# A graph attention kernel: three groups turned before they are centred, and their node sum moved from TensorE to VectorE

### What is the reference?

```python
def _L0_gnn_ref(x, adj, W, a):
    h = x @ W.T
    a1, a2 = (a[:F_OUT], a[F_OUT:])
    s_i = h @ a1
    s_j = h @ a2
    e = jax.nn.leaky_relu(s_i[:, None] + s_j[None, :], negative_slope=0.2)
    att = jnp.where(adj > 0, e, jnp.asarray(NEG_INF, dtype=e.dtype))
    att = jax.nn.softmax(att, axis=1)
    h_prime = att @ h
    return h_prime
...
def _L1_gnn_ref(adjacency, inputs, attention_projection, W, b):
    adj = adjacency.astype(attention_projection.dtype)
    x = attention_projection * adj @ inputs
    x = jax.nn.relu(x @ W + b)
    return x
h = jnp.maximum(_layernorm(x, axis=-1), 0.0)
x = x + _L0_gnn_ref(h, adj, L0_gnn_W, L0_gnn_a)
h = jnp.maximum(_layernorm(x, axis=-1), 0.0)
x = x + _L1_gnn_ref(adj, h, adj, L1_gnn_W, L1_gnn_b)
return x
```

### Which lines change?

- Groups 0 to 2 are turned by TensorE as they came, uncentred (`turn_whole_x`), each tile as soon as it is there. A product of the negated means with the identity is then added in the same bank (`take_means`), and ScalarE takes relu while it copies the bank to `hT`. Groups 3 to 7 are centred first, as before.
- `hT` holds six groups and not three; TensorE sums the nodes over tiles 12 to 31 only. The sum over tiles 0 to 11 is made by VectorE from `hT` and a row of rs on all partitions (`rs_row`), which goes through `s_dram` like the scores, after the first score row has arrived. `nsum` is added to `sumT`, and the product that makes `lone` moves to between group 0 and group 1 of TensorE.
- Chunk 1 of group 0 is parted as chunk 0 was: all products with `pos` first, then all with `neg`. `low_of_f(0)` follows `high_of_f(0)` tile by tile. Group 1 leaves the loop of TensorE so that its last bank can wait for `lone_made`.
- The 14 products of ones by ones at TensorE's beginning (`WARM`) are gone.

```diff
-SUMS = (8, 16, NJ)
+SUMS = (16, 24, NJ)
 LATE = (NJ - NT * NB) // 4
 AHEAD = 3
-WARM = 14
...
+        HELD = 2 * NT
+        hT = work[:, 0:HELD * IG]
+        products = work[:, HELD * IG:HELD * IG + QB * F]
+        rs_row = hc[:, 0:NT * IG]
...
+                if k == 0:
+                    sp.wait_ge(rs_squared, 1)
+                    sp.wait_ge(row_here, 16)
+                    for q in range(P // 32):
+                        sp.dma_start(rows[q][0:NT * NB, :],
+                                     rs_squares[q * 32:q * 32 + NT * NB, :]).then_inc(rs_sent, 16)
+                    sp.wait_ge(rs_sent, 16 * (P // 32))
+                    sp.dma_start(rs_row[:, :],
+                                 s_dram[0:NT * NB * P].partition_broadcast(P)).then_inc(rs_here, 16)
...
-            for q in range(XQ):
-                act.wait_ge(nm_made, q + 1)
-                for j in range(q * QB, (q + 1) * QB):
+            def centre(g):
+                act.wait_ge(nm_made, g // 2 + 1)
+                for j in range(g * NB, (g + 1) * NB):
                     ins = a(hc[:, j * F:(j + 1) * F], x[:, j * F:(j + 1) * F], ACT.Relu, bias=nm[:, j:j + 1])
-                    if j % NB == NB - 1:
-                        ins.then_inc(hc_made, 1)
-                if q == 0:
-                    act.wait_ge(wa_summed, 1)
-                    a(wa[:, :], aux[3][:, 0:2 * F + 2], ACT.Copy).then_inc(wa_made, 1)
-                    act.wait_ge(ht_turned, 1)
-                    a(hT[:, 0:IG], acc[0][:, :], ACT.Copy).then_inc(ht_by_act, 1)
-                if q == 2:
-                    act.wait_ge(si_turned, 1)
-                    a(s_turned[0:NB, :], acc[3][0:NB, 0:P], ACT.Copy).then_inc(s_turned_made, 1)
+                ins.then_inc(hc_made, 1)
+
+            def centred_turned(g):
+                act.wait_ge(x_centred, g + 1)
+                a(hT[:, turned_at(g):turned_at(g) + IG], turned_bank(g)[:, :], ACT.Relu).then_inc(ht_by_act, 1)
+
+            act.wait_ge(wa_summed, 1)
+            a(wa[:, :], aux[3][:, 0:2 * F + 2], ACT.Copy).then_inc(wa_made, 1)
+            centred_turned(0)
+            centred_turned(1)
+            centre(3)
+            centred_turned(2)
+            centre(4)
+            centre(5)
+            act.wait_ge(si_turned, 1)
+            a(s_turned[0:NB, :], acc[3][0:NB, 0:P], ACT.Copy).then_inc(s_turned_made, 1)
+            centre(6)
+            centre(7)
...
+                    if m == 0 and j < NB - 1:
+                        last.then_inc(first_high, 1)
...
-            keys(0, 1, end=2)
+            keys(0, 1, end=1)
...
-            turned_x(1)
             dve.wait_ge(cols_summed, 1)
             dve.wait_ge(x_devs, 1)
             dve.wait_ge(consts, 5)
             scores_of(0).then_inc(si_made, 1)
-            turned_x(2)
...
+            split_pos(0, 0, 0)
             dve.wait_ge(rsc_made, 1)
             dve.wait_ge(f_made, 2)
             dv.tensor_tensor(Gs[:, :].rearrange("p (k j) -> p k j", k=2), Fs[:, :].rearrange("p (k j) -> p k j", k=2),
                             rsc[:, :].unsqueeze(1).to_broadcast([P, 2, NJ]), ALU.mult).then_inc(g_made, 1)
-            split_pos(0, 0, 0)
...
+            dv.transpose(rs_squares[:, :], rs[:, :]).then_inc(rs_squared, 1)
...
-            dve.wait_ge(lone_summed, 1)
-            dv.tensor_copy(lone[:, 0:F], aux[3][:, 0:F]).then_inc(lone_made, 1)
             dve.wait_ge(row_here, 16)
             keys(1, 0, NCH)
+            dve.wait_ge(rs_here, 16)
+            for g in range(NT):
+                if g:
+                    dve.wait_ge(nodes_scaled, g)
+                dv.tensor_tensor_reduce(out=tt[:, 0:IG], in0=hT[:, turned_at(g):turned_at(g) + IG],
+                                        in1=rs_row[:, g * IG:(g + 1) * IG], scale=1.0, scalar=0.0, op0=ALU.mult,
+                                        op1=ALU.add, accum_out=nsum[:, g:g + 1]).then_inc(nodes_scaled, 1)
+            dve.wait_ge(nodes_scaled, NT)
+            for g in range(NT):
+                dve.wait_ge(sum_here, g + 1)
+                dv.tensor_scalar(sumT[:, :], sumT[:, :], nsum[:, g:g + 1], None, ALU.add).then_inc(sum_here, 1)
 
             def group(g, late=False):
                 t = g * NCH
                 gather(g - 1, [0], paired)
                 gather(g - 1, [1], paired)
                 gather(g - 1, [2, 3], paired)
+                if not paired:
+                    dve.wait_ge(lone_summed, 1)
+                    dv.tensor_copy(lone[:, 0:F], aux[3][:, 0:F]).then_inc(lone_made, 1)
                 split(g, 1, t + 1, late)
...
-                              start=(j == 0), stop=(j == NJ - 1), skip_group_check=True)
+                              start=(j == NT * NB), stop=(j == NJ - 1), skip_group_check=True)
                 if hi == NJ:
                     last.then_inc(nodes_summed, 1)
 
-            pe.wait_ge(consts, 2)
-            for _ in range(WARM):
-                mm(aux[1][:, 0:P], ones[:, :], ones[:, :], start=True, stop=True, skip_group_check=True)
+            def turn_whole_x(g):
+                pe.wait_ge(x_here[g], 16)
+                for b in range(NB):
+                    j = g * NB + b
+                    mm(turned_bank(g)[:, b * P:(b + 1) * P], x[:, j * F:(j + 1) * F], ident[:, :],
+                       start=(b == 0), stop=False, is_transpose=True, skip_group_check=True)
+
+            def take_means(g):
+                pe.wait_ge(nm_made, g // 2 + 1)
+                for b in range(NB):
+                    j = g * NB + b
+                    last = mm(turned_bank(g)[:, b * P:(b + 1) * P], nm[:, j:j + 1].to_broadcast([P, P]), ident[:, :],
+                              start=False, stop=(b == NB - 1), skip_group_check=True)
+                last.then_inc(x_centred, 1)
...
+            pe.wait_ge(ident_made, 1)
+            for g in range(NT):
+                turn_whole_x(g)
             pe.wait_ge(a_spread, 2)
...
-            pe.wait_ge(ident_made, 1)
-            turn_x(0)
-            turn_x(1)
+            take_means(0)
+            take_means(1)
             pe.wait_ge(wa_made, 1)
             pe.wait_ge(ht_by_act, 1)
             cols(0)
+            take_means(2)
+            pe.wait_ge(ht_by_act, 2)
+            cols(1)
             pe.wait_ge(w0t_here, 16)
             project_x(0)
-            turn_x(2)
             pe.wait_ge(si_made, 1)
             nc.tensor.transpose(acc[3][0:NB, 0:P], s_cols[:, 0:NB], ident[:, :]).then_inc(si_turned, 1)
-            pe.wait_ge(ht_by_dve, 1)
-            cols(1)
-            pe.wait_ge(x_devs, 1)
-            sum_nodes(0, SUMS[0])
+            pe.wait_ge(ht_by_act, 3)
+            cols(2)
+            pe.wait_ge(hc_made, 1)
+            pe.wait_ge(x_devs, 2)
+            sum_nodes(NT * NB, SUMS[0])
             pe.wait_ge(s_turned_made, 1)
             first_row()
             project_x(1)
-            pe.wait_ge(ht_by_dve, 2)
-            pe.wait_ge(cols_read, 1)
-            cols(2)
-            pe.wait_ge(x_devs, 2)
+            pe.wait_ge(x_devs, 3)
+            pe.wait_ge(hc_made, 3)
             sum_nodes(SUMS[0], SUMS[1])
 
             pe.wait_ge(smax_made, 1)
             mm(aux[2][:, 0:P], ones[:, :], tt[:, 0:P], start=True, stop=True,
                skip_group_check=True).then_inc(smax_spread, 1)
-            pe.wait_ge(hc_made, NG)
+            pe.wait_ge(hc_made, NG - NT)
             pe.wait_ge(x_devs, XQ)
             sum_nodes(SUMS[1], SUMS[2])
-            turn_x(AHEAD)
             pe.wait_ge(less_max, 1)
             project_x(2)
+            turn_x(AHEAD)
 
...
+                    if isinstance(t, int) and t == NCH and b == NB - 1:
+                        pe.wait_ge(lone_made, 1)
...
-            first_chunk()
+            parted_chunk(0)
             turn_x(AHEAD + 1)
-            pe.wait_ge(ht_by_act, 2)
+            pe.wait_ge(ht_by_act, NT + 1)
             project_x(AHEAD)
             for c in range(1, NCH):
-                chunk(0, c, c)
+                if c == 1:
+                    parted_chunk(c)
+                else:
+                    chunk(0, c, c)
                 if c + AHEAD + 1 < NG:
                     turn_x(c + AHEAD + 1)
                 if c + AHEAD < NG:
-                    pe.wait_ge(ht_by_dve, c + 2)
+                    pe.wait_ge(ht_by_dve, c)
                     project_x(c + AHEAD)
-                if c == NG - AHEAD:
-                    pe.wait_ge(ht_by_dve, NG - 2)
-                    mm(aux[3][:, 0:F], sumT[:, :], w0t[:, :], start=True, stop=True,
-                       skip_group_check=True).then_inc(lone_summed, 1)
+            pe.wait_ge(sum_here, NT + 1)
+            mm(aux[3][:, 0:F], sumT[:, :], w0t[:, :], start=True, stop=True,
+               skip_group_check=True).then_inc(lone_summed, 1)
+            for c in range(NCH):
+                chunk(1, c, NCH + c)
             pe.wait_ge(w_here, 32)
-            pe.wait_ge(lone_made, 1)
-            with pe.Fori(1, NG) as g:
```

(94 more changed lines are left out.)

### Where does the old version spend its time?

One profiled execution on the slowest core, in us unless ns is written; L12 is line 12 of the kernel. 1 busy time (PEld: TensorE's weight loads), 2 busy tenths in 40 slices (PEclk: granted clock), 3 DMA queues, 4 the chain that ended last, 5 costly groups with the idle time before them and its releaser, 6 DMA issues.

```text
span 380.6 us, 8102 instructions
## 1 busy us (share of the span) xinstructions
PE 375.1 (99%) x3111; PEld 293.7 (77%) x3111; DVE 230.2 (60%) x739; ACT 196.5 (52%) x435; POOL 53.1 (14%) x97
## 2 busy tenths in 40 slices
PE   7999999999999999999999999999999999999996
PEld 7999999888888888888888888885445555454496
DVE  5989998998778778778768768757101110110112
ACT  4999796677677677686686686642201000000000
POOL 3821110032040030010120120111310000000000
PEclk9999999999999999999999999999999999999999
DMA  7799999809999679402967964000899950000000
GB/s 248 65 107 142 113 108 108 87 2 186 110 108 108 70 69 109 42 1 16 94 59 73 90 61 49 0 0 0 83 111 105 132 97 0 29 28 0 30 29 28
DMA packets 9567, 27.57 MB, mean 72 GB/s; under 512 B 1352, under 2 KB 2248, under 8 KB 9416
## 3 DMA queue, kind: packets, MB, share of 16 engines
q0 software_dynamic: 5760, 20.97, 54.5%
q1 hardware_dynamic: 3496, 6.24, 5.0%
q10 hardware_dynamic: 288, 0.07, 0.1%
HBM read 88.08 MB, written 2.11 MB: 237 GB/s over the span
## 4 chain that ended last, share of the span: by engine, by line
PE 97%; DMA 1%; ACT 1%; DVE 1%; issue 0%; SPq 0%; POOL 0%
PE acc L926 29%; PE aux L1003 29%; PE aux L929 26%; PE acc L986 2%; PE aux L858 2%; PE aux L823 2%; PE acc L934 2%; PE acc L932 2%; DMA x<-x_dram 1%; PE aux L865 1%; ACT M L380 1%; PE aux L849 1%; PE acc L954 0%; PE acc L945 0%; PE acc L871 0%; DVE st L516 0%
## 5 line engine op out<-in xcount | busy, mean ns | idle before, releaser
L926 PE MATMUL acc<-XAB,pos 128*128 128x258 f16 x1008 | 223.3, 273 | 0.1
L929 PE MATMUL aux<-XAB,neg 128*128 128x258 f16 x896 | 197.7, 272 | 0.0
L398 ACT ACTIVATE key<-s_row,bsj 128x512 fp8e4<-128x512 f32 x192 | 123.6, 718 | 29.2 <-DVE neg L633 28.9
L926 PEld LDWEIGHTS acc<-XAB,pos 128*128 128x128 fp8e4 x1008 | 97.7, 97 | 13.9 <-issue 1.7
L929 PEld LDWEIGHTS aux<-XAB,neg 128*128 128x128 fp8e4 x896 | 87.1, 97 | 11.4
L1003 PE MATMUL aux<-M,h 128*128 128x512 fp8e4 x384 | 83.9, 379 | 0.0
L1003 PEld LDWEIGHTS aux<-M,h 128*128 128x128 f16 x384 | 37.6, 98 | 44.0
L804 DVE TENSOR_TENSOR tt<-acc,b 128x128 f32<-128x128 f32 x32 | 7.3, 285 | 94.1 <-PE acc L986 94.1
L626 DVE TENSOR_TENSOR pos<-M,key 128x512 uint32<-128x512 uint32 x64 | 44.1, 690 | 23.7 <-PE aux L929 17.2
L495 ACT ACTIVATE uT<-aux 128x512 f32<-128x512 f32 (+2 forms) x10 | 5.1, 512 | 102.9 <-PE aux L1003 95.6
L633 DVE TENSOR_TENSOR neg<-M,pos 128x512 uint32<-128x512 uint32 x64 | 44.3, 692 | 2.2
(11 more groups left out here) (108 smaller groups left out, 291.0 us busy)
## 6 DMA issues: line engine op xcount, KB each, us to landing
M<-adj_dram POOLq DMA_DIRECT2D x32, 512.0 KB, 14.6
XAB<-adj_dram POOLq DMA_DIRECT2D x8, 512.0 KB, 20.0
x<-x_dram SPq DMA_DIRECT2D x8, 256.0 KB, 4.8
out_dram<-x SPq DMA_DIRECT2D x7, 256.0 KB, 2.0
s_row<-s_dram SPq DMA_DIRECT2D x1, 1280.0 KB, 8.8
s_row<-s_dram SPq DMA_DIRECT2D x1, 512.0 KB, 11.6
out_dram<-x SPq DMA_DIRECT2D x1, 128.0 KB, 1.8
out_dram<-x SPq DMA_DIRECT2D x2, 64.0 KB, 1.6
```

What stands on the lines that cost most here:

```text
L398: last = a(key[:, o + k * IG:o + (k + 1) * IG].bitcast(F8), s_row[:, g * IG:(g + 1) * IG], ACT.Relu, bias=bsj[:, j:j + 1], scale=BIG, satu ...
L926: mm(acc[b][:, 0:2 * W], dp, XA[:, j, :, :].rearrange("p k w -> p (k w)"), start=first, stop=end, skip_group_check=True)
L929: last = mm(aux[b][:, 0:2 * W], dn, XB[:, j, :, :].rearrange("p k w -> p (k w)"), start=first, stop=end, skip_group_check=True)
```

### How long did it take before?

| | us |
|---|---|
| median of 3 runs | 382.48 |
| the profiled execution | 382.43 |
| its span in the trace | 380.6 |
| TensorE busy | 375.1 (99%) |
| VectorE busy | 230.2 (60%) |
| ScalarE busy | 196.5 (52%) |
| GpSimd busy | 53.1 (14%) |
| DMA engines, 20 to 70 us | a share of 1.00 to 1.07 in each stretch of 5 us |

### What was predicted before the run?

TensorE was taken to bound the kernel; the late rs row would move group 1's start from 61.3 to near 67.5 us, and nothing behind gives time back: plus 6.2 us, so 388.6 us, range 383.0 to 392.0.

### Faster or slower?

Slower: a run takes 1.3% more time than it did.

The changed kernel takes 388.47 us, the median of 4 runs (387.38 to 389.67), against 382.60 us before (4 runs, 382.44 to 383.95): ratio 1.0134, 95% interval 1.0084 to 1.0183. It is slower by 5.9 us. The profiled executions have spans of 380.6 us before and 386.0 us after.

A forecast was written before the change was run, and what follows sets the result against it.

The forecast's parts named there:

- a wrong starting point: At TensorE's group 1: the forecast counted its delay from a start today at 61.3 us.
- Main cause: Ahead of group 1: VectorE waits for the rs row's second DRAM trip, behind the score row's; plus 6.2 us.
- The landing: Return of the rs row through DRAM: near 62 us, after 39 us, about 9 us writes, 13 to 17 us load.
- VectorE behind the landing: Before group 1: reductions and additions 2.7 us, then keys, masks and first gather 2.6 us; start near 67.5 us.
- The early gain: Group 0: first column product near 8.3 us, not 9.97; first chunk, at 25.20 us today, 2 to 3 us earlier.
- TensorE leaves the early gain as idle time: Before group 1: TensorE idles away the 2 to 3 us gained early; nothing behind gives time back.
- The strongest other way: Second trip meets emptier queues, lands before 55 us; 1.5 to 2.5 us gain stays, 380.5 us; chance of faster 0.17.

### Why was the prediction right?

The predicted time was 388.6 us and the measured one 388.47 us. The cause was named rightly, but that the two numbers agree so closely is luck: two terms of the sum were off against each other. Group 1 of TensorE began 3.5 us earlier than forecast, and a slow clock of 2.2 us and 0.5 us from a wrong starting point were not counted: 6.2 - 3.5 + 2.2 + 0.5 is the 5.4 us between the profiled spans.

- **Main cause, right.** The cause named was that the row of rs makes a second trip through DRAM behind the first, beside adjacency loads that keep the DMA engines full, and that VectorE waits for it ahead of group 1. In the trace both trips stand in the chain one behind the other, VectorE waits 3.56 us, and TensorE stands idle for 4.2 us between group 0 and group 1. With the two trips side by side and the same work on every engine, the kernel took 383.25 us and not 388.47 us: 5.2 of the 5.9 us.
- **The landing, mis-sized.** The prediction put it near 62 us, by 39 us for the first trip, 9 us for the writes, and 13 to 17 us for 768 KB, more than the 11.6 us of 512 KB before (these terms give 61 to 65 us, so 62 us is near their lower end). Measured were 38.1 us, 8.6 us (38.15 to 46.71) and 11.5 us, so it landed at 58.3 us. The last leg hardly grew with its size: 768 KB against 512 KB took 11.5 against 10.5 us in this profile, and 10.8 against 10.2 and 11.2 against 10.9 us in the two others with the trips one behind the other.
- **VectorE behind the landing, right.** 2.7 and 2.6 us were estimated, 3.05 and 2.7 us measured. Group 1 then began at 64.0 us, not at 67.5 us (62, 2.7 and 2.6 make 67.3). The late start cost 3.2 us, counted from 60.8 us, where the prediction had 6.2 us, counted from a product that is not the group's first.
- **The clock, missing from the sum.** In a gap of 4.8 us with 4.2 us of idle time the granted clock fell to 0.50 and stayed there until the stretch from 68 to 69 us, and group 1 took 2.2 us longer. With 19 products of ones in the gap the clock stayed at 1.00 and the 2.2 us were gone, though group 1 began at 64.9 us. The Trainium skill ("TensorE: Matmul & The Clock Gate", section "HAM oscillation — how this bites in real kernels") describes the same thing, a wait for a transfer that sends TensorE to half its clock so that the next work starts slow; this trace agrees, with a granted clock of 0.50 in the 2 us before the work and in the 4 us behind its start. The price is not fixed: in the profile with the removed products of ones put back, a gap of 4.1 us cost 1.35 us of slow clock.
- **The early gain, right for the profile, mostly from another place.** The first column product was put near 8.3 us, against 9.97 us before, and came at 9.54 us, since the raw transposes and the small products before the means ran until 7.6 us. The first chunk was forecast 2 to 3 us earlier and came 2.0 us earlier (23.01 against 25.04 us); 1.6 us of that lie between the first column product and the first chunk, a stretch of 13.5 us and not 15.1. With the trips side by side the first chunk came only 0.7 and 0.9 us earlier in two profiles.
- **"TensorE leaves the early gain as idle time", right.** It waited at the border of group 0 and group 1, and the gain was gone.
- **The strongest other way, half right.** It said that an early landing leaves 1.5 to 2.5 us of gain, at 380.5 us. With the row in time the kernel was level with before (383.25 us against 382.94 us). What was missed is that VectorE's sums then take 1.1 us themselves: without them 382.12 us. And group 0 ended only 0.35 us earlier than before in the profile with the trips side by side (60.46 against 60.81 us), as it had begun only 0.7 us earlier.

The 14 products of ones that the change took away are not the cause: putting them back gave 387.89 us against 388.47 us with the late row, and 382.92 us against 383.21 us with the row in time, differences within the spread of the runs. The beginning of group 0 varied by 1.35 us between profiles (23.01 to 24.36 us), and all of it arises before 11 us: from the first column product to the first chunk it is 13.4 to 13.5 us in every profile of this beginning. What varied was the length of TensorE's first products. Two small ones behind the transposes (four instructions) took 0.74 us in the profile of the change and 1.15 us with the trips side by side, and the first 8 products of the means (16 instructions) 2.0 us and 2.8 to 3.0 us. Why they stay slow for longer in one execution than in another is open.

### What carries over to other kernels?

Work taken off the bounding engine is only a gain if the data of its replacement arrive before that engine gets there: write down when each leg of a trip through DRAM can start, and take the leg's time from the profile while the DMA engines are as full as they will be. If two such trips don't need each other, send them together into separate memory; that alone was worth 5.2 us here. Price a gap on TensorE at its length and the slow clock behind it; here a gap of 4.8 us cost another 2.2 us, and one of 4.1 us another 1.35 us. And what is moved to an idle engine is not free: three sums of 3 us in all cost 1.1 us even with their data in time.

### What did the runs show of the hardware?

The length of a trip went with what else the DMA engines had to do, and hardly with its bytes. Four small writes took 8.0 us (1.0 KB each) and 8.6 us (1.5 KB each) from the first issue to the next load with a DMA share of 0.97 to 1.07 in stretches of 5 us, but four of 2.5 KB took 2.3 us at 88 us, where the share was 0.01. The timeline of SyncE in the changed kernel (a load follows the writes as soon as they have landed):

```profile
38.15 1.51 SPq L285 DMA_DIRECT2D s_dram<-rs_squares  x4
46.71 0.34 SPq L288 DMA_DIRECT2D M<-s_dram  x1
88.41 1.40 SPq L277 DMA_DIRECT2D s_dram<-si_squares  x4
90.73 0.34 SPq L279 DMA_DIRECT2D s_row<-s_dram  x1
```

And its page, where the largest broadcast landed fastest:

```profile
s_row<-s_dram SPq DMA_DIRECT2D x1, 1280.0 KB, 7.3
M<-s_dram SPq DMA_DIRECT2D x1, 768.0 KB, 11.5
s_row<-s_dram SPq DMA_DIRECT2D x1, 512.0 KB, 10.5
```

The 1280 KB were issued at 90.73 us, 0.7 us ahead of four adjacency loads. So it was in seven of the eight profiles, and there they took 6.9 to 8.8 us. With the products of ones in TensorE's gap those loads happened to be issued first, 0.65 us ahead of the same broadcast (90.14 and 90.79 us), and its page has:

```profile
s_row<-s_dram SPq DMA_DIRECT2D x1, 1280.0 KB, 12.8
```

So the same bytes took 5.5 us longer from behind the adjacency loads, in one profile.

The Trainium skill ("DMA: Bandwidth & Descriptors", section "Queues, rings and completion order") says that each DMA engine takes turns between the queues that have work, a whole packet at a time. The trace agrees as far as a small transfer is slow beside full queues; no run here shows the turns themselves.

The granted clock in the records is 1.00 in the first 10 us, but the first 8 products of the means, in the same place of the program, took 2.0 us with the change alone and 3.0 us with the trips side by side. So in the first microseconds of a span the length of the products tells more than the clock column.
